# A projection's bias: added to x by POOL, or accumulated by TensorE as a row of ones times the bias

### What does this kernel compute?

```python
def xattn(q, k, v, Wc, bc):        # 16 heads in 4 groups, head dimension 32
    scores = jnp.einsum('bghsd,bgtd->bghst', qh, kh) * scale
    probs = jax.nn.softmax(scores, axis=-1)
    out = jnp.einsum('bghst,bgtd->bghsd', probs, vh)
    return out @ Wc.T + bc

x = x + jnp.tanh(g_xattn[0]) * xattn(layernorm(x), ctx_512, ctx_512, Wc, bc)
x = x + jnp.tanh(g_ffn[0]) * ffn(layernorm(x), ...)   # top 2 of 16 experts, and a shared expert
```

### What was edited?

The bias is loaded as one row instead of being broadcast to 128 partitions. VectorE splits that row once into a high and a low part in fp32r, and copies a row of ones. For each tile TensorE first multiplies the row of ones by each bias part, with a contraction of one row, into the projection's bank. The scaling by tanh(g) is then that of L890. POOL's addition and its semaphores go.

```diff
@@ -116,7 +116,12 @@
         probs = own(H * P)
         probsT = own(HG * D).rearrange("p (j n) -> p j n", j=HG)
         xn2 = own(2 * D).rearrange("p (u n) -> p u n", u=2)
-        bias_out = own(D)
+        bias_row = own(D)
+        bias_parts = nc.alloc_sbuf_tensor_at("bias_parts", [P, 2, D], F32R, offset=experts_at + used[0] * 4)
+        used[0] += 2 * D
+        ones_r = nc.alloc_sbuf_tensor_at("ones_r", [P, P], F32R, offset=experts_at + used[0] * 4)
+        used[0] += P
+        ones_f = own(P)
         neg_max = own(H)
         row_sum = own(H)
         inv_sum = own(H)
@@ -194,11 +199,10 @@
         consts = sem("consts")
         consts_p = sem("consts_p")
         gates_tanh = sem("gates_tanh")
-        bias_scaled = sem("bias_scaled")
+        bias_high, bias_low = sem("bias_high"), sem("bias_low")
 
         st1, mv1, ve1, rs1, xn1 = (sem(n) for n in ("st1", "mv1", "ve1", "rs1", "xn1"))
         st2, mv2, ve2, rs2, xn2s = (sem(n) for n in ("st2", "mv2", "ve2", "rs2", "xn2s"))
-        xb_done = sem("xb_done")
         keys_loaded = [sem(f"keys_loaded{n}") for n in range(2)]
         xT_done, qT_saved = sem("xT_done"), sem("qT_saved")
         scored = sem("scored")
@@ -266,7 +270,7 @@
             with nc.allow_non_contiguous_dma(reason="the gates"):
                 sp.dma_start(tanh_g[:, 0:1], g_xattn.rearrange("(a o) -> a o", a=1).to_broadcast([P, 1])).then_inc(loaded, 16)
                 sp.dma_start(tanh_g[:, 1:2], g_ffn.rearrange("(a o) -> a o", a=1).to_broadcast([P, 1])).then_inc(loaded, 16)
-                sp.dma_start(bias_out, bc.rearrange("(a o) -> a o", a=1).to_broadcast([P, D])).then_inc(loaded, 16)
+                sp.dma_start(bias_row[0:1, :], bc.rearrange("(a o) -> a o", a=1)).then_inc(loaded, 16)
             load_keys(1)
             sp.dma_start(wc, wc_t.rearrange("(j p) n -> p j n", p=P)).then_inc(wc_loaded, 16)
             load_x(2)
@@ -317,6 +321,7 @@
 
             pool.memset(minus_half[:, :], -0.5)
             pool.memset(ident[:, :], 0.0)
+            pool.memset(ones_f, 1.0)
             pool.memset(ones_bf[:, :], 1.0)
             pool.memset(tri_e, 1.0).then_inc(consts, 1)
             pool.wait_ge(consts, 1)
@@ -343,12 +348,6 @@
                 p4 = probs[:, j * D:(j + 1) * D].rearrange("p (g t) -> p g t", g=NG)
                 s4 = inv_sum[:, j * NG:(j + 1) * NG].unsqueeze(2).to_broadcast([P, NG, P])
                 pool.tensor_tensor(p4, p4, s4, ALU.mult).then_inc(normed[j], 1)
-
-            def add_bias(b):
-                if b == 0:
-                    pool.wait_ge(bias_scaled, 1)
-                need(pool, xn1, b + 1)
-                pool.tensor_tensor(xs[:, b, :], xs[:, b, :], bias_out, ALU.add).then_inc(xb_done, 1)
 
             for i in range(STEPS):
                 if has(i, 3):
@@ -371,8 +370,6 @@
                 if has(i, 3):
                     norm(i - 3, 2)
                     norm(i - 3, 3)
-                if has(i, 2):
-                    add_bias(i - 2)
 
             pool.wait_ge(tokens_done, 1)
             for n in range(2):
@@ -438,12 +435,16 @@
                 if half == 0:
                     need(pe, oT_high, b + 1)
                     need(pe, x1_done, b)
+                    if b == 0:
+                        pe.wait_ge(bias_low, 2)
+                    for part in range(2):
+                        pe.matmul(wc_bank[:, :], ones_r[0:1, :], bias_parts[0:1, part, :], start=(part == 0), stop=False)
                     for j in range(HG):
                         if b == 0:
                             pe.wait_ge(wc_lows, j + 1)
                         for w in (wc_high, wc_low):
                             pe.matmul(wc_bank[:, :], oT_parts[:, u, 0, j * P:(j + 1) * P], w[:, j, :],
-                                      start=(j == 0 and w is wc_high), stop=False)
+                                      start=False, stop=False)
                 else:
                     need(pe, oT_low, b + 1)
                     for j in range(HG):
@@ -886,7 +887,6 @@
 
             def add_attention(b):
                 need(dve, wc_done, b + 1)
-                need(dve, xb_done, b + 1)
                 nc.vector.scalar_tensor_tensor(xs[:, b, :], wc_bank[:, :], tanh_g[:, 0:1], xs[:, b, :],
                                                ALU.mult, ALU.add).then_inc(x1_done, 1)
 
@@ -951,7 +951,11 @@
                     max_of(i - 2, 1)
                     if i == 2:
                         dve.wait_ge(gates_tanh, 1)
-                        nc.vector.tensor_scalar(bias_out, bias_out, tanh_g[:, 0:1], None, ALU.mult).then_inc(bias_scaled, 1)
+                        nc.vector.tensor_copy(bias_parts[0:1, 0, :], bias_row[0:1, :]).then_inc(bias_high, 1)
+                        dve.wait_ge(bias_high, 1)
+                        nc.vector.tensor_tensor(bias_parts[0:1, 1, :], bias_row[0:1, :], bias_parts[0:1, 0, :].bitcast(F32),
+                                                ALU.subtract).then_inc(bias_low, 1)
+                        nc.vector.tensor_copy(ones_r[0:1, :], ones_f[0:1, :]).then_inc(bias_low, 1)
                     max_of(i - 2, 2)
                     invert(i - 2, 0)
                 if i == 3:
```

### Where does the old version spend its time?

The page is one execution under the profiler, slowest core; times in us unless marked ns, Lnnn a source line. Parts: engine busy times, 40 slices in busy tenths (PEclk is TensorE's granted clock), DMA queues, the critical chain, the costliest instruction groups (busy, mean ns, idle before and its releaser), DMA issues.

```text
span 464.1 us, 9339 instructions
## 1 busy us (share of the span) xinstructions
PE 422.6 (91%) x2917; PEld 280.8 (61%) x2917; DVE 303.1 (65%) x681; ACT 225.0 (48%) x774; POOL 176.4 (38%) x200
## 2 busy tenths in 40 slices
PE   2688998999989987989699999999999999999997
PEld 2455666666756753434355665556555488888885
DVE  3489989988999745990355555545555887856513
ACT  2869998899799813200144344434443633112211
POOL 3655767576757610002322332233300277730000
PEclk9989999999999999999799999999999999999999
DMA  6413475332221105928415544455442377840202
GB/s 187 142 58 87 151 244 162 94 110 73 69 75 40 48 24 203 448 97 363 157 59 169 184 159 145 154 181 171 146 118 92 115 234 243 284 122 0 90 0 90
DMA packets 27549, 64.84 MB, mean 140 GB/s; under 512 B 5104, under 2 KB 7152, under 8 KB 27248
## 3 DMA queue, kind: packets, MB, share of 16 engines
q1 hardware_dynamic: 21744, 45.40, 27.9%
q0 software_dynamic: 5760, 18.88, 13.5%
HBM read 45.39 MB, written 18.87 MB: 138 GB/s over the span
## 4 chain that ended last, share of the span: by engine, by line
PE 72%; DVE 13%; ACT 8%; issue 4%; DMA 1%; POOL 0%; DVEq 0%; ACTq 0%
PE bank L645 19%; PE bank L607 15%; PE bank L404 9%; PE bank L621 7%; ACT experts L704 6%; PE bank L445 5%; PE bank L462 3%; PE bank L513 3%; PE bank L497 2%; PE bank L450 2%; DVE experts L861 2%; PE bank L504 2%; DVE experts L874 1%; DVE oT_parts L879 1%; PE bank L596 1%
## 5 line engine op out<-in xcount | busy, mean ns | idle before, releaser
L704 ACT ACTIVATE experts<-bank,experts 128x128 f32<-128x128 f32 x256 | 91.7, 415 | 3.2 <-DVE experts L861 3.2
L383 POOL DMA_INDIRECT gathered<-xn_dram,slot_token x40 | 38.6, 964 | 127.5 <-PE bank L404 89.3
L345 POOL TENSOR_TENSOR experts<-experts 128x512 f32<-128x512 f32 x64 | 66.3, 1046 | 39.4 <-DVE experts L868 39.4
L404 PE MATMUL bank<-ident,experts 128*128 128x128 f32 x384 | 60.9, 291 | 19.1 <-DVE experts L856 9.6
L607 PE MATMUL bank<-experts,shared 128*64 x320 | 75.0, 388 | 0.0
L610 PE MATMUL bank<-xnT,shared 128*64 128x256 f32 x320 | 74.9, 388 | 0.0
L404 PEld LDWEIGHTS bank<-ident,experts 128*128 128x128 f32 x384 | 45.5, 147 | 40.4 <-DVE experts L856 12.9
L704 ACT ACTIVATION_READ_ACCUMULATOR experts<-bank,experts 128x1 f32 x256 | 65.5, 256 | 0.0
L645 PE MATMUL bank<-x_parts,ws_parts 128*128 128x512 f32 x264 | 61.7, 391 | 0.0
L607 PEld LDWEIGHTS bank<-experts,shared 128*64 128x64 f32 x320 | 42.9, 139 | 24.7 <-issue 4.7
L645 PEld LDWEIGHTS bank<-x_parts,ws_parts 128*128 128x128 f32 x264 | 49.6, 188 | 10.7 <-issue 0.5
(11 more groups left out here) (138 smaller groups left out, 727.0 us busy)
## 6 DMA issues: line engine op xcount, KB each, us to landing
y_dram<-shared SPq DMA_DIRECT2D x40, 256.0 KB, 2.3
xs<-x SPq DMA_DIRECT2D x16, 256.0 KB, 3.2
experts<-keys_t SPq DMA_DIRECT2D x64, 64.0 KB, 1.9
xn_dram<-experts SPq DMA_DIRECT2D x16, 256.0 KB, 3.3
experts<-w_t SPq DMA_DIRECT2D x1, 4096.0 KB, 14.0
out<-xs SPq DMA_DIRECT2D x16, 256.0 KB, 2.9
ws_down<-wc_t SPq DMA_DIRECT2D x1, 1024.0 KB, 7.4
experts<-ctx SPq DMA_DIRECT2D x4, 256.0 KB, 3.8
```

Source lines behind the costliest of these rows:

```text
L345: pool.tensor_tensor(p4, p4, s4, ALU.mult).then_inc(normed[j], 1)
L383: pool.indirect_dma_start(gathered[:, t % RING, :], None, xn_dram, bass.IndirectOffsetOnAxis(ap=slot_token[:, t:t + 1].bitcast(U32), axis= ...
L404: last = pe.transpose(dst[:, c * P:(c + 1) * P], src[:, c * P:(c + 1) * P], ident[:, :])
L704: last = nc.scalar.activation(probs[:, h * P:(h + 1) * P], bank[j][:, g * P:(g + 1) * P], ACT.Exp, bias=neg_max[:, h:h + 1], accum_out=row ...
```

### What were the times without the change?

| | us |
|---|---|
| Median of 3 runs (463.80 to 466.73) | 465.33 |
| The profiled execution, its own time | 466.16 |
| Its span | 464.1 |
| PE busy | 422.6 (91%) |
| VectorE busy | 303.1 (65%) |
| ScalarE busy | 225.0 (48%) |
| POOL busy | 176.4 (38%) |
| VectorE busy in 60 to 90 us of the span | 26.99 of 30 |
| PE busy there | 27.42 of 30 |
| ScalarE busy there | 25.45 of 30 |
| POOL busy there | 20.94 of 30 |

### What was predicted before the run?

No engine alone but a chain of waits through VectorE, TensorE and ScalarE bounds the attention stage. Tiles +2.7 us less perhaps 1 of slack, start about +0.8 partly on path: about +2, 465.3 to 467.3 us, between 463.0 and 471.5.

### Faster or slower?

The kernel now needs 1.5% more time.

| | before | after |
|---|---|---|
| Median, us (4 runs each) | 465.85 (463.80 to 466.73) | 472.12 (471.34 to 473.45) |
| The profiled execution's own time, us | 466.16 | 471.56 |
| Its span, us | 464.1 | 469.7 |
| PE busy, 60 to 90 us | 27.42 | 28.32 |
| VectorE busy, 60 to 90 us | 26.99 | 25.01 |

The changed kernel takes 1.0146 times as long, 95% interval 1.0121 to 1.0172: 6.3 us more, just outside the predicted range.

What follows compares the result with a forecast made beforehand.

Steps and rivals of the forecast that it cites:

- No engine alone bounds the stage: Attention stage, first 150 us: waits chain from VectorE's normalisation through TensorE and ScalarE's exponentials back to VectorE, about 9.3 us a step.
- POOL's 1.27 us are worth nothing by themselves: POOL's removed addition, 1.27 us a tile: its freed time gains nothing, as POOL waits over 2 us a step for VectorE.
- Beside the addition the normalisation takes 0.88 instead of 0.54 us, and gets 0.34 us back: VectorE's normalisation, beside POOL's addition: expected to fall from 0.88 to 0.54 us, with VectorE's later work 0.34 us sooner.
- That normalisation is on the path in nearly every step: Attention stage: the 0.34 us gain counts in nearly every step, directly or through the projection's input.
- The two matmuls cost 0.46 us, and 0.05 us for the one-row operand: TensorE's projection, behind the wait for the attention output: two added matmuls cost 0.46 us a tile, operand switch 0.05 more.
- +0.17 us a tile, times sixteen, less 1 us of slack: Attention stage: +0.51 - 0.34 = +0.17 us a tile, +2.7 us over sixteen, perhaps 1 us less through slack between engines.
- +0.8 us at the start, some of it on the path: Kernel start: three one-row VectorE operations replace one wide scaling, adding about 0.8 us, some of it on the path.
- The other side: Attention stage: additions slow more than the normalisation, matmuls fall in slack of ScalarE-bound steps; 460 us; over 1% faster 0.12.

### Why the kernel became slower, and why the prediction was wrong

The attention stage is a pipeline with one step per tile of 128 tokens; every fourth step holds the router's matmuls too, and the others are called ordinary here. The main cause: two bias matmuls per tile stand behind the last wait of the projection, in a loop through TensorE and VectorE that sets the step. They cost 0.66 us in an ordinary step, and 0.85 us where TensorE had no wait to hide its switch to one-row operands. With them taken out and all else kept, the kernel took 463.49 instead of 472.12 us. With the same two matmuls issued earlier, in TensorE's wait for the normalisation, it took 463.90 us.

Point by point, the prediction said:

- **No engine alone bounds the stage; the chain goes through VectorE, TensorE and ScalarE.** Right, and the lengths came out of the experiments: 8.87 us for the loop of TensorE and VectorE without bias or collision (seen in one step of each of two kernels), and 9.11 us for the one that also passes ScalarE's exponentials. ScalarE alone isn't the limit there: with no bias at all it still waited 0.96 us a step for TensorE's transposes.
- **POOL's 1.27 us are worth nothing by themselves.** Right. With the addition kept and only moved by one wait, the kernel took 463.77 us, against 465.93 us before and 463.49 us with no bias at all.
- **Beside the addition the normalisation takes 0.88 instead of 0.54 us, and gets 0.34 us back.** Right in kind, and small: in most ordinary steps it fell from 0.94 to 0.52 us. GPSIMD Engine Reference of the Trainium skill, section Specifications, says that POOL shares its SBUF interfaces with VectorE and contends with some of its instructions; the trace agrees: this pair lost 0.42 us to each meeting. But the refund hangs on when the two meet. With matmuls and addition together the normalisation took 0.52 us as well, and the kernel 472.18 us: the matmuls alone had already parted the two.
- **That normalisation is on the path in nearly every step.** This is where the prediction failed first. The chain that it was read from does show the normalisation with 0.85 us in a step with the router's matmuls (80.67 us), but ScalarE's copy holds the router there all the same. With only POOL's addition moved, the normalisation took 0.52 us, and the two router steps 9.53 and 9.50 us, against 9.48 and 9.50 us before.
- **The two matmuls cost 0.46 us, and 0.05 us for the one-row operand.** Here a term was mis-sized. The 0.46 us is right: over 128 rows the pair cost 0.46 us. What one-row operands cost on top was 0.20 us in an ordinary step and 0.38 us in a step with the router's matmuls, where TensorE doesn't wait in front of the projection. TensorEngine Tiling (Array Packing) of the Trainium skill, section Key Properties, says that changing the tiling mode drains TensorE; the trace agrees: the first Wc matmul behind the one-row pair was followed by the next after 0.34 us, as when TensorE starts from idle in the kernel before, and behind a 128-row pair after 0.22 us.
- **+0.17 us a tile, times sixteen, less 1 us of slack.** This is the sum that failed. The refund was counted in all sixteen tiles and the price at its lowest. Ten ordinary steps took 0.21 us more on average (2.08 us). Two steps with the router's matmuls took 1.05 us more each, since ScalarE's copy and not the normalisation holds the router there, and both switches show. The last two, with no tile left to normalise, took 0.69 and 0.83 us more, and the end of the stage 0.63 us more. Together that is 6.33 us where the prediction had 2.7, and 4.25 of them are these four steps and the end. No slack came off.
- **+0.8 us at the start, some of it on the path.** The size is right: the three one-row operations took 0.42, 0.68 and 0.21 us, and from the first of them to VectorE's next instruction were 1.19 us, against 0.41 us for the one wide scaling. None of it showed in the time, as VectorE waited 2.01 us for TensorE behind them in both kernels, and then went on at 21.08 us (21.12 before). The first cast came 0.36 us sooner, which the change can't claim: the two other kernels with the same three operations had it at 26.20 and 26.05 us, against 25.77 here and 26.13 before. The next step was 0.77 us shorter, as the granted clock stayed at 1.00 where the profile before had 0.50. So the stage ended 5.20 us later, and not 6.33. A single profile of each doesn't say how often the clock falls there.
- **The other side: 460 us, if the additions slow more than the normalisation and the matmuls fall in slack.** Neither held. With the addition kept and only moved, steps took 9.09 us, against 9.11 us with no bias at all, so it slowed nothing else that shows. And the loop through ScalarE's exponentials, 9.11 us a step, kept even the kernel without any bias at 463.49 us.

What stays open: the 0.4 us between the stage's difference (5.20) and the span's (5.6), and the 0.7 us by which the medians differ more than the spans, weren't taken apart. The clock may bear on both: in the three of 32 executions in which the kernel before had a mean granted clock of 1.00 it took 463.58 to 463.95 us, about 2 us less than its median.

### What carries over to other kernels?

Price an addition to a software pipeline step by step, in each kind of step it has (ordinary, with extra work, draining), and count a refund only in the steps whose loop passes through the instruction that got faster. A chain of waits names one of two waits that may end almost together, so look at what else would have held the next instruction. Then look at where the added work stands against the waits of its engine: moving the same two matmuls from behind the wait for the cast to an earlier idle place took 8.2 us off the kernel. If an instruction is slow because another engine's work meets it, one later wait may give what removing that work would: here 2.2 us, with nothing removed.

### What did the runs show of the hardware that was not expected?

- A pair of 512-column fp32r matmuls with one-row operands among 128-row ones cost 0.66 us behind a wait and 0.85 us without one, the same pair over 128 rows 0.46 and 0.47 us. Fewer rows cost more time.
- On VectorE the number of rows made no difference: a cast of 512 columns to fp32r, a subtraction and a cast of 128 columns took 0.42, 0.68 and 0.21 us on one row, and 0.43, 0.69 and 0.22 us on 128 rows.
- A 128x512 fp32 normalisation on VectorE took 0.93 us when it began 0.62 us into a 1.27 us addition on POOL, and 0.52 us, no longer than alone, when it began 1.04 us into it, though the last 0.23 us of the addition still ran beside it. In the kernel before it met the addition 12 times, beginning 0.39 to 0.83 us into it and lasting 1.16 to 0.73 us, and ended 0.28 or 0.29 us after the addition's end each time. So it looks held until the addition is over rather than slowed in proportion.
- The granted clock fell to 0.50 at 28 to 30 us in the profiles of the kernel before, of the one without matmuls and of the one with matmuls and addition together, behind 1.83 to 1.90 us of idle PE, and stayed at 1.00 in the other four, behind 1.57 to 1.90 us: the changed kernel had the longest of these and kept its clock. At the lower clock the matmuls of the projection took 0.63 us each instead of 0.39. TensorE: Matmul & The Clock Gate of the Trainium skill, section "Part 1: The HAM clock gate", says that the clock is set by how busy TensorE has just been, between 1.2 and 2.4 GHz, and that the moment varies from run to run; the profiles agree in that kernels with and without the change are on both sides.
